# Two layer normalisations move from VectorE to ScalarE, and gate and sum become one operation

**Trace summary.** How to read it: one execution, slowest core, us unless ns; L and a number is a source line. 1 busy time by engine, 2 the same in 40 slices (tenths; PEclk the granted TensorE clock), 3 DMA queues, 4 the chain that set the end, 5 groups by cost and what they waited for, 6 DMA issues and landing times. The chain is left out here.

```text
span 1088.7 us, 40044 instructions
## 1 busy us (share of the span) xinstructions
PE 993.2 (91%) x13498; PEld 832.6 (76%) x13498; DVE 832.1 (76%) x2572; ACT 593.0 (54%) x1415; POOL 615.7 (57%) x963
## 2 busy tenths in 40 slices
PE   4999999999899998579999997999999999899993
PEld 3778787787678786369999995787888788788882
DVE  1777777777887777555555555799999999999984
ACT  1666666666556665135555553345556565555564
POOL 2333333333267778456654546568777777677646
PEclk9999999999999999579999998999999999999996
DMA  3411122333333320125545553111111111111101
GB/s 78 97 41 41 41 46 54 82 81 74 72 87 109 101 67 29 46 83 161 152 140 137 144 154 95 37 35 37 35 39 35 37 35 37 32 38 35 35 21 33
DMA packets 106902, 74.39 MB, mean 68 GB/s; under 512 B 21360, under 2 KB 98288, under 8 KB 106736
## 3 DMA queue, kind: packets, MB, share of 16 engines
q1 hardware_dynamic: 98544, 55.40, 19.5%
q0 software_dynamic: 8192, 16.79, 5.4%
HBM read 38.60 MB, written 33.55 MB: 66 GB/s over the span
## 5 line engine op out<-in xcount | busy, mean ns | idle before, releaser
L691 ACT ACTIVATE arena<-PS 77x512 f32<-77x512 f32 (+4 forms) x736 | 308.1, 441 | 384.0 <-PE PS L1268 258.6
L1268 PE MATMUL PS<-arena 128*32 128x128 f32 (+5 forms) x9488 | 427.7, 289 | 45.1 <-DVE arena L1237 21.5
L1268 PEld LDWEIGHTS PS<-arena 128*32 128x32 f32 (+4 forms) x9488 | 343.8, 145 | 109.6 <-DVE arena L1237 31.5
L614 POOL DMA_INDIRECT moe_in<-moe_results,slot x128 | 129.1, 1009 | 139.3 <-PE PS L1268 74.3
L1268 PE MATMUL PS<-w,arena 128*128 x960 | 187.5, 314 | 0.5 <-ACT arena L691 0.4
L528 POOL DMA_INDIRECT moe_rows<-moe_in,slot x128 | 125.6, 981 | 60.3 <-issue 31.5
L548 POOL TENSOR_TENSOR arena<-arena,minus_half 128x2 f32<-128x2 f32 (+1 forms) x70 | 47.7, 682 | 196.8 <-DVE arena L867 196.3
L1268 PEld LDWEIGHTS PS<-w,arena 128*128 128x128 f32 x960 | 134.0, 193 | 13.6 <-issue 1.7
L1149 DVE TENSOR_TENSOR arena<-PS,b_rows 128x256 f32<-128x256 f32 x160 | 67.8, 424 | 84.2 <-PE PS L1268 82.1
L1268 PEld LDWEIGHTS PS<-arena,wk_wq 128*128 128x128 f32 x512 | 79.8, 196 | 45.4 <-issue 42.8
L1161 DVE TENSOR_REDUCE arena<-PS 128x8 f32<-128x616 f32 x128 | 96.4, 795 | 12.9 <-PE PS L1268 10.3
(11 more groups left out here) (147 smaller groups left out, 1622.0 us busy)
## 6 DMA issues: line engine op xcount, KB each, us to landing
moe_rows<-zeros SPq DMA_DIRECT2D x64, 160.0 KB, 2.5
arena<-moe_rows SPq DMA_DIRECT2D x40, 256.0 KB
moe_results<-arena SPq DMA_DIRECT2D x40, 256.0 KB
residual<-in_x SPq DMA_DIRECT2D x64, 64.0 KB
w<-in_W SPq DMA_DIRECT2D x32, 128.0 KB
arena<-in_ctxC SPq DMA_DIRECT2D x64, 64.0 KB
out<-arena SPq DMA_DIRECT2D x64, 64.0 KB, 1.6
arena<-in_ctxT SPq DMA_DIRECT2D x32, 77.0 KB, 2.0
```

The lines of the kernel that those rows point to most:

```text
L614: g.indirect_dma_start(out=gathered(b, k), out_offset=None, in_=ys_flat[b // CB][:, :], in_offset=bass.IndirectOffsetOnAxis(ap=POS[k][:, b ...
L691: A.activation(o, i, ACT.Copy).then_inc(s[done], 1)
L1268: return T.matmul(o, l, r, start=start, stop=stop)
```

**Old kernel.**

| what | value |
|---|---|
| time, median of 3 runs | 1094.37 us (1091.45 to 1095.49) |
| time of the profiled execution | 1090.47 us |
| span in its trace | 1088.7 us |
| TensorE matmul busy | 993.2 us, 91% |
| VectorE busy | 832.1 us, 76% |
| ScalarE busy | 593.0 us, 54% |
| GpSimd busy | 615.7 us, 57% |

**Computes.**

```python
# layer 2, for each block; x is [128, 128]
x = x + tanh(g_xattn[1]) * attention(layernorm(x), ctx, ctx)   # 16 heads of 8 wide, with biases
h = layernorm(x).astype(bfloat16)
x_q = (h.astype(float32) / s_in).astype(float8_e4m3fn)
y = (x_q @ k_q) * (s_in * s_k)
x = x + tanh(g_ffn[1]) * (y.astype(bfloat16) + bias)
# layernorm(x) = (x - mean) / sqrt(var + eps)
```

**Modification.** Before, VectorE made both normalised tensors with (x - mean) * rsc (xn3 at lag 2, xb4 at lag 9). After, VectorE makes one two-column operation, nbc = -mean * rsc for both, and ScalarE makes x * rsc + nbc for each. Before, the output was made by a ScalarE pass (y4b * gate) and a VectorE sum one step later; after, by one VectorE operation, and the pipeline has 17 lags and not 18. ScalarE's copy of the queries (QT1) moves ahead of its copy of the values (V1).

```diff
--- before.py
+++ after.py
@@ -115,7 +115,7 @@
     SETUP_STEPS = 12
     TAIL = NKB * P
     LOOP0 = 16
-    LAST_LAG_A, LAST_LAG_B, LAST_LAG_C = 7, 6, 17
+    LAST_LAG_A, LAST_LAG_B, LAST_LAG_C = 7, 6, 16
     LOOPB = 32
     LEADC = LAST_LAG_C + 1
     TURN = 8
@@ -277,7 +277,7 @@
         xqT4 = [cc(D // 2).bitcast(BF16) for _ in range(2)]
         y4 = [cc(D // 2).bitcast(BF16) for _ in range(2)]
         y4b = [cc(D // 2).bitcast(BF16) for _ in range(2)]
-        obs = [cc(D) for _ in range(2)]
+        nbc = [cc(2) for _ in range(2)]
         ob = [cc(D) for _ in range(2)]
 
         cs = Carver()
@@ -295,10 +295,10 @@
             stats2 agg2 xn2_made XN_kept xT2_mm xT2_cp lg_mm lg_made
             ro ro_slots pick ro_e ro_cnt ro_et ro_done ro_exp scat_made0 scat_made1
             xs_loaded0 xs_loaded1 xsT_mm xsT_cp h_mm h_made hT_mm hT_cp y_mm y_made ys_stored0 ys_stored1
-            gy_made0 gy_made1 ctxc_loaded c_consts u_made x2_made x2b_made stats3 agg3 varc_made rsc_made xn3_made xT3_mm xT3_cp
+            gy_made0 gy_made1 ctxc_loaded c_consts u_made x2_made x2b_made stats3 agg3 varc_made rsc_made nb_made xn3_made xT3_mm xT3_cp
             QT_mm QT_cp KT_mm KB_made S1_mm mx1_made mxT_mm mxT_cp ST_mm exp1 V1_mm V1_cp den_mm rd1_made num_mm OT1_made
             Y1_mm x3_made stats4 agg4 xb4_made z4_made
-            m4_made c4_made t4_made q4_made n4_made xq4_made xqT_mm xqT_cp y4_mm y4_made y4b_made obs_made ob_made out_stored0 out_stored1""".split()
+            m4_made c4_made t4_made q4_made n4_made xq4_made xqT_mm xqT_cp y4_mm y4_made y4b_made ob_made out_stored0 out_stored1""".split()
         s = {n: sem(n) for n in names}
 
         block = ctx.enter_context(nc.Block())
@@ -321,6 +321,10 @@
 
             at = k * CB + b % CB
             return XN[:, at:at + 1, :].rearrange("q o d -> q (o d)")
+
+        def res(b):
+
+            return XR[:, bass.ds(b, 1), :].rearrange("q o d -> q (o d)")
 
         def row(ap, parts=P):
 
@@ -640,7 +644,7 @@
                 if (b := t.at(15)) is not None:
                     p = t.par(15)
                     pool.wait_ge(s["y4_made"], b + 1)
-                    wait_free(pool, s["obs_made"], b - 1)
+                    wait_free(pool, s["ob_made"], b - 1)
                     g.tensor_tensor(y4b[p], y4[p], fbias[:, :], ALU.add).then_inc(s["y4b_made"], 1)
                 for b, k in gathers_of(t.value)[:-1]:
 
@@ -780,15 +784,20 @@
                     wait_edge(act, t, s["num_mm"], b - 1)
                     A.activation(PT1[t.par(6)].rearrange("q (g w) -> q g w", g=NG), PS[:, 4:4 + NG, 0:TAIL], ACT.Exp,
                                  scale=DH1 ** -0.5).then_inc(s["exp1"], 1)
+                if (b := t.at(4)) is not None:
+                    wait_edge(act, t, s["QT_mm"], b + 1)
+                    wait_edge(act, t, s["ST_mm"], b - 1)
+                    A.activation(QT1[t.par(4)], PS[:, 4, TAIL:], ACT.Identity, bias=bq1[:, 0:1]).then_inc(s["QT_cp"], 1)
+                if (b := t.at(2)) is not None:
+                    act.wait_ge(s["nb_made"], b + 1)
+                    wait_free(act, s["xT3_mm"], b - 1)
+                    A.activation(xn3[t.par(2)], res(b), ACT.Identity, bias=nbc[t.par(0)][:, 0:1],
+                                 scale=rsc[t.par(1)][:, 0:1]).then_inc(s["xn3_made"], 1)
                 if (b := t.at(6)) is not None:
                     act.wait_ge(s["V1_mm"], b + 1)
                     wait_edge(act, t, s["mxT_mm"], t.seen(5, 1))
                     wait_edge(act, t, s["num_mm"], b - 1)
                     cp(V1[t.par(6)], PS[:, 2, 0:TAIL], "V1_cp")
-                if (b := t.at(4)) is not None:
-                    wait_edge(act, t, s["QT_mm"], b + 1)
-                    wait_edge(act, t, s["ST_mm"], b - 1)
-                    A.activation(QT1[t.par(4)], PS[:, 4, TAIL:], ACT.Identity, bias=bq1[:, 0:1]).then_inc(s["QT_cp"], 1)
                 if (b := t.at(14)) is not None:
                     wait_edge(act, t, s["y4_mm"], b + 1)
                     wait_free(act, s["y4b_made"], b - 1)
@@ -797,10 +806,11 @@
                     wait_edge(act, t, s["mxT_mm"], b + 1)
                     wait_edge(act, t, s["V1_mm"], t.seen(6, 1))
                     A.activation(nmT1, PS[:, 2, TAIL:], ACT.Copy, scale=-1.0).then_inc(s["mxT_cp"], 1)
-                if (b := t.at(16)) is not None:
-                    act.wait_ge(s["y4b_made"], b + 1)
-                    wait_free(act, s["ob_made"], b - 1)
-                    A.activation(obs[t.par(16)], y4b[t.par(16)], ACT.Copy, scale=tg[:, 3:4]).then_inc(s["obs_made"], 1)
+                if (b := t.at(9)) is not None:
+                    act.wait_ge(s["nb_made"], b + 8)
+                    wait_free(act, s["z4_made"], b - 1)
+                    A.activation(xb4[t.par(9)], res(b), ACT.Identity, bias=nbc[t.par(0)][:, 1:2],
+                                 scale=rsc[t.par(1)][:, 1:2]).then_inc(s["xb4_made"], 1)
                 if (b := t.at(10)) is not None:
                     act.wait_ge(s["xb4_made"], b + 1)
                     wait_free(act, s["xq4_made"], b - 3)
@@ -820,9 +830,6 @@
                 chain[name] += 1
                 ins.then_inc(s[name], 1)
                 dve.wait_ge(s[name], chain[name])
-
-            def res(b):
-                return XR[:, bass.ds(b, 1), :].rearrange("q o d -> q (o d)")
 
             dve.wait_ge(s["w_loaded"], 16 * len(loads))
             V.tensor_tensor(lbias[:, 0, :], lbias[:, 0, :], lbias[:, 1, :], ALU.add).then_inc(s["lb_made"], 1)
@@ -1175,16 +1182,15 @@
                                     ALU.bitwise_and).then_inc(s["m4_made"], 1)
                 largest(0)
                 largest(1)
-                if (b := t.at(2)) is not None:
-                    dve.wait_ge(s["rsc_made"], b + 1)
-                    wait_free(dve, s["xT3_mm"], b - 1)
-                    V.tensor_scalar(xn3[t.par(2)], res(b), mvc[t.par(1)][:, 0:1], rsc[t.par(1)][:, 0:1], ALU.subtract,
-                                    ALU.mult).then_inc(s["xn3_made"], 1)
-                if (b := t.at(9)) is not None:
-                    wait_edge(dve, t, s["rsc_made"], b + 8)
-                    wait_free(dve, s["z4_made"], b - 1)
-                    V.tensor_scalar(xb4[t.par(9)], res(b), mvc[t.par(1)][:, 2:3], rsc[t.par(1)][:, 1:2], ALU.subtract,
-                                    ALU.mult).then_inc(s["xb4_made"], 1)
+                one, two = t.at(2), t.at(9)
+                if one is not None or two is not None:
+
+                    cols = slice(0 if one is not None else 1, 2 if two is not None else 1)
+                    dve.wait_ge(s["rsc_made"], t.value - 1)
+                    wait_free(dve, s["xn3_made"], t.seen(3))
+                    wait_free(dve, s["xb4_made"], t.seen(10))
+                    V.scalar_tensor_tensor(nbc[t.par(0)][:, cols], mvc[t.par(1)].rearrange("q (l c) -> q l c", c=2)[:, cols, 0],
+                                           -1.0, rsc[t.par(1)][:, cols], ALU.mult, ALU.mult).then_inc(s["nb_made"], 1)
                 if (b := t.at(1)) is not None:
                     p = t.par(1)
                     dve.wait_ge(s["u_made"], b + 1)
@@ -1222,12 +1228,12 @@
                     V.reciprocal(rd1, PS[:, 1, 0:P]).then_inc(s["rd1_made"], 1)
                 if (b := t.at(1)) is not None:
                     dve.wait_ge(s["stats3"], b + 1)
-                    wait_free(dve, s["xn3_made"], b - 1)
+                    wait_free(dve, s["nb_made"], t.value - 2)
                     apart(dve)
                     V.bn_aggr(mvc[t.par(0)][:, 0:2], st3).then_inc(s["agg3"], 1)
                 if (b := t.at(8)) is not None:
                     dve.wait_ge(s["stats4"], b + 1)
-                    wait_free(dve, s["xb4_made"], b - 1)
+                    wait_free(dve, s["nb_made"], t.value - 2)
                     apart(dve)
                     V.bn_aggr(mvc[t.par(0)][:, 2:4], st4).then_inc(s["agg4"], 1)
                 if (b := t.at(7)) is not None:
@@ -1250,11 +1256,11 @@
                     p = t.par(11)
                     dve.wait_ge(s["m4_made"], b + 1)
                     V.tensor_scalar(c4[p], c4[p], FP8_LEAST, FP8_ROUND, ALU.max, ALU.mult).then_inc(s["c4_made"], 1)
-                if (b := t.at(17)) is not None:
-                    p = t.par(17)
-                    dve.wait_ge(s["obs_made"], b + 1)
+                if (b := t.at(16)) is not None:
+                    p = t.par(16)
+                    dve.wait_ge(s["y4b_made"], b + 1)
                     wait_free(dve, s[f"out_stored{p}"], (b - p) * 8)
-                    V.tensor_tensor(ob[p], obs[p], res(b), ALU.add).then_inc(s["ob_made"], 1)
+                    V.scalar_tensor_tensor(ob[p], y4b[p], tg[:, 3:4], res(b), ALU.mult, ALU.add).then_inc(s["ob_made"], 1)
 
             for span in c_spans():
                 run_steps(dve, NB, *span, step_c, TURN, LEADC)
```

**Effect.** Slower: a run takes 2.4% more time than it did.

The kernel became slower: 1117.73 us (median of 8 runs, 1114.33 to 1122.08) against 1092.02 us (8 runs, 1088.18 to 1095.49), a ratio of 1.0239 with a 95% interval of 1.0216 to 1.0262. The span in the trace grew by 27.1 us, from 1088.7 to 1115.8 us.

The account below looks back on a forecast made before the run. VectorE was taken to set the pace in the second attention, with TensorE binding next. Saving 0.36 us on about 57 steps (20 us), plus a drain about 1 us shorter, led to 1074 us, range 1067 to 1086.

Parts of the forecast that it names:

- a gain in the drain alone: End of the second attention: the drain is one step shorter, about 1 us less, minus what the first steps may not give.
- ScalarE, forecast to fit the added passes: ScalarE per step: loses one pass of some 0.45 us, gains two; the net 0.45 us fits in 2.60 us idle.
- the strongest reason for a slower kernel: Added ScalarE passes make TensorE wait 0.5 us per step, ending near 1100 us; chance of slower 0.04.
- VectorE relieved, TensorE waiting less: Second attention steps: VectorE sheds net about 0.6 us; TensorE's 0.40 us wait before the score matmuls can be given back.
- the forecast was 0.36: Steady steps of the second attention: saving put at 0.36 us per step, limited by TensorE and the reciprocal's start.
- TensorE's own work as 5.55 us per step: Second attention: once its 0.40 us wait is given up, TensorE's own 5.55 us per step binds.
- the two normalisations gave 0.82 us: VectorE's step: losing normalisations of 486 and 490 ns, with starts about 0.41 us apart, frees 0.83 us.
- the 0.15 to 0.2 foreseen: VectorE's step: the added two-column operation costs about 0.15 to 0.2 us.
- the 20 us of the forecast: Second attention, 720 to 1060 us: 0.36 us saved on each of about 57 steps, 20 us.
- The sum as one operation of about 340 ns: VectorE's final sum grows from 285 ns to about 340 ns, as the other such three-operand operations.

**Why the prediction was wrong.**

The forecast was 1074 us, faster; the kernel took 1117.7 us, slower than before by a ratio of 1.0239.

**The step that failed: the pipeline, one step shorter, was priced as a gain in the drain alone, "about 1 us".** The shorter lag of the output sum was the main cause of the loss, through a wait for the output store that the forecast did not have. The output buffers are two, and the store of a block is issued by SyncE behind a context load that waits for the value matmuls of a later block. Counting lags would have shown it before any run: the store that must free the buffer for block b is issued in step b+16, and the sum moved from step b+17 into just that step. The sum is ready some 1.3 us after the issue, and no store landed in under 1.5 us. So the sum waited in 39 of 41 steps, 24.3 us of 270, and a step grew from 6.00 to 6.59 us on average. With the store issued ahead of the context load and nothing else changed, the kernel took 1081.7 us instead of 1117.7; with four output buffers instead of two, 1077.9 us. With the output part of the change alone it took 1119.7 us. With the same exchange of store and load in the kernel before, where no sum waits, nothing changed (1092.4 us). So the cause is settled by taking the wait away in two ways and by making it alone.

**Why the wait outweighed the relief of VectorE.** The wait is a link in a loop of its own: value matmuls, context load, output store, sum, maxima, transpose of the maxima, value matmuls. What VectorE sheds outside this loop does not shorten it, and a store that lands late lengthens it: in one step the sum started 3.53 us after the store's issue and in another 1.64 us, a difference of 1.89, and the first step was 1.92 us longer than the second (7.96 against 6.04). Steps with a quick store, 1.5 to 1.7 us, took about 6.1 us, hardly more than before, though VectorE was relieved; the steps around late stores, up to 3.4 us, took 6.5 to 8.3 us and make nearly all of the loss. Stores as late as 3.3 us were there in the kernel before too, where the room of over 7 us hid them. Part of the loss, an estimated 5 of 27 us at most, is TensorE at the 1.2 GHz level for three spells that followed idle times of 2 us, which the wait had made. The loop fits the fact that the full change (1117.7 us) and the output part alone (1119.7 us) end so close together, although VectorE carries two normalisations more in the latter.

**ScalarE, forecast to fit the added passes: right.** The forecast named these passes as the strongest reason for a slower kernel, at 1100 us, and that was the wrong place. With only the normalisations moved, and so one ScalarE pass more than in the full change, the kernel took 1085.7 us, less than before.

**VectorE relieved, TensorE waiting less: right in direction, too large in size.** Once the wait for the store is gone, TensorE's wait before the score matmuls falls from 0.40 us per step to 0.19 (9.1 us in 47 waits with four buffers), not to about zero; the median from one final sum to the next is 5.79 us against 5.99. That is a saving of 0.20 us per step, and the forecast was 0.36. It took TensorE's own work as 5.55 us per step, but a step of 6.00 us less the wait of 0.40 is 5.60, and its busy time, 75.00 us of 80, gives 5.63. By the mean starts on the timelines, 760 to 1030 us, the two normalisations gave 0.82 us of VectorE's step, as forecast. The two-column operation took 0.24, a little above the 0.15 to 0.2 foreseen, and two terms were missing. The second of the two expert sums, which follows where the normalisations were, grew from 0.31 to 0.51 us from start to start, and the time before the reciprocal grew from 0.19 to 0.35 us; VectorE is idle in part of that, 0.09 us, and what fills the rest is open. VectorE stays busy for 78.6 us of 80 with four buffers, so it still nearly sets the pace. So even without the wait the gain was 10 us (store first) to 14 us (four buffers), not the 20 us of the forecast.

**The sum as one operation of about 340 ns: right**, 344 ns with four buffers. The output part seems to have a worth of its own once its buffer is free: the full change with the store issued first took 1081.7 us and with four output buffers 1077.9 us, the normalisations alone 1085.7 us. The runs of the first and the last touch (1081.3 to 1082.7 and 1081.9 to 1086.9), those of the middle one do not.

**What to carry to other kernels.**

A lag that is shortened moves one operation against everything that does not move with it. For each buffer that it writes, count in which step the last reader is released, DMA queues included: a store is issued where it stands in its queue's program order, behind whatever the entry ahead of it waits for, and lands later still, here 1.5 to 3.4 us after its issue. Count with the longest landing and not with the median: a quick store cost a step about 0.1 us here, a late one up to 2. If the new step is the same as that of the issue, give the buffer more copies or move the store ahead in its queue. Moving the store was worth 36 us here and needs nothing; four buffers were worth 40 us and take two more tiles of 64 KB.

**What the runs showed of the hardware.**

**Stores of one size land at very different times.** The 64 KB output stores took 1.6 to 3.3 us in the kernel before and 1.5 to 3.4 us in the changed one. The late ones come in bursts, and at about the same times in both (near 800, 880 and 960 us, for instance). What makes them late is open.

**An operation taken off VectorE does not take its contention along.** Two lines of the kernel with four buffers, the first of GpSimd, the second of VectorE, which start together:

```profile
901.31 0.42 POOL L648 TENSOR_TENSOR arena<-arena,ffn_bias 128x128 bf16<-128x128 bf16 x1
901.32 0.57 DVE L1197 SCALAR_TENSOR_TENSOR residual<-moe_in,gate_w,arena 128x128 f32<-128x128 f32 x1
```

And two of the changed kernel, where the VectorE operation had already begun when GpSimd's started:

```profile
907.40 0.34 DVE L1197 SCALAR_TENSOR_TENSOR residual<-moe_in,gate_w,arena 128x128 f32<-128x128 f32 x1
907.46 0.60 POOL L659 TENSOR_TENSOR arena<-arena 128x128 f32<-128x128 f32 x1
```

The same expert sum takes 0.57 us when GpSimd starts first and 0.34 us when it starts first itself; then GpSimd's own operation takes 0.60 us, where its mean is 0.47. The kernel before has both cases: of its 45 expert sums from 760 to 1030 us, the 9 that started while GpSimd was at work on a tensor took 0.53 to 0.56 us, and the 36 others 0.34. In the first pair GpSimd's line comes first and ends at 901.73, and VectorE's ends 0.16 us after it. In the steady steps the two normalisations, 486 and 490 ns, had stood in this place; once they were gone, all 46 expert sums started while GpSimd was at work, and their mean rose from 383 to 581 ns (four buffers). The Trainium skill, "SBUF — State Buffer", section "SBUF: two separate sides", says that VectorE operations with two SBUF inputs and GpSimd operations that read SBUF take one port pair as an exclusive lock, and that the one that starts first keeps it for its whole length, while the other fully blocks. The trace agrees in the direction, for whichever starts second is the one that is longer, but not in a full block: after the end of GpSimd's line at 901.73 a blocked sum of 0.34 us would have ended at 902.07, and it ended at 901.89. The VectorE operation that follows, which has one input in PSUM (L1202), took 0.34 us in the changed kernel whether GpSimd was at work when it started (15 times) or not (26 times). No run here tested the lock by itself.
